# A second copy of the split q and k, one read of each projection by ScalarE, and both parts made by GpSimd

## Chip, cores and metric

One core of one Trainium2 chip runs the kernel. The metric is device time in microseconds (us), the median of several executions. A profile is of one execution. Engines are named as in the profile: PE is TensorE (PEld its weight loads), DVE is VectorE, ACT is ScalarE, POOL is GpSimd, SP is SyncE, and SPq the queue from which SyncE issues DMAs.

## What is computed

A transformer block over x of 8 batches x 512 positions x 256 features, in float32, with a condition vector per batch that shifts and scales both layer norms:

```python
t_attn = t_emb @ wt_attn + bt_attn
shift_a, scale_a = jnp.split(t_attn, 2, axis=-1)
xn = _layernorm(x, ln1_w, ln1_b) * (1.0 + scale_a[:, None, :]) + shift_a[:, None, :]
q = (xn @ wq + bq).reshape(B, S, H, hd).transpose(0, 2, 1, 3)      # H = 16, hd = 16; k and v likewise
scores = jnp.einsum('bhqd,bhkd->bhqk', q, k) / math.sqrt(hd)
attn = jax.nn.softmax(scores, axis=-1)
out = jnp.einsum('bhqk,bhkd->bhqd', attn, v).transpose(0, 2, 1, 3).reshape(B, S, D)
x = residual + (out @ wo + bo)
xn = _layernorm(x, ln2_w, ln2_b) * (1.0 + scale_f[:, None, :]) + shift_f[:, None, :]
x = x + (jax.nn.gelu(xn @ w1 + b1, approximate=False) @ w2 + b2)   # hidden width 1024
```

## The kernel before

Each engine runs its own instruction stream, and semaphores join them. Matrix products take their operands in a reduced float32 form (float32r). So that nothing is lost, an operand is split into a high part, rounded to that form, and a low part, the rest; a product is hi x hi + hi x lo + lo x hi.

**Batches, steps, tiles.** Attention runs first, batch after batch (loops over `i`, with batch 0, batch 7 and a tail written out), then the MLP, batch after batch. In attention a batch is four steps, g = 0 to 3, and a step handles one unit of four heads. A step is 16 tiles, t = 0 to 15. In tile t of step s TensorE computes one score tile of unit s (`scores`, 128 x 512, L908), whose row maximum VectorE takes at once (`neg_max`, L727, straight from PSUM), and one tile of unit s − 2 with the maximum already subtracted (`shifted`, L923), of which ScalarE takes the exponential (`probs`, L470). `shifted` has two banks, so tile t waits for the exponential of tile t − 2; `scores` has three, so a tile waits for the maximum of about three tiles before. After tiles 2, 6, 10 and 14 TensorE multiplies four finished `probs` tiles with the values, eight matmuls into `pv` (L896).

**Work put between the tiles.** After every fourth tile TensorE does one piece of other work, in PSUM bank `work`, in an order written out by hand (`project`): after tiles 8 and 12 of step 0 the q and k projections for the second half of the batch's heads, after tiles 0 and 4 of step 1 the value projections, after tiles 8 and 12 of step 1 the transposes of the next batch's normalised input, after tiles 8 and 12 of step 2 the q and k projections for the first half of the next batch's heads, and in step 3 the output projection of the batch before. All six matmuls of a q or k product are at L823. ScalarE's stream has the matching reads behind the same tiles (`take_qk`, `take_v`, `take_x`, `take_attn`), between two exponentials. Each engine works strictly in its written order, so a read that must wait holds up the exponentials behind it.

**The split of q and k.** `take_qk(b, n)` has n = 0, 1 for q and k of the first half of the heads (step 2 of the batch before), and n = 2, 3 for the second half (step 0). It reads the product from PSUM twice: L431 writes it rounded into `q_hi` or `k_hi`, L433 writes it in full into `q_lo` or `k_lo`. GpSimd's `split_qk` (L339) then subtracts the high part from the full one, in place, and raises `qk_lo_ok`. There is one `q_hi`, `q_lo`, `k_hi`, `k_lo` for both halves of the heads, so before it writes, `take_qk` waits on `stack_in` until both units that are cut from the old contents have been loaded.

**The stacks.** SyncE copies the parts by DMA into `q_stack` and `k_stack`, with rows as the score products want them: `load_stacks` issues twelve DMAs for a unit, six for q (hi, hi, lo, two each), then six for k (hi, lo, hi). It runs for unit s + 1 when step s begins, since the slot comes free with the last `shifted` tile of unit s − 3, and asks for `qk_lo_ok` ahead of the q loads and again ahead of the k loads. Behind it, in the same queue, come the two loads of the row maxima (`load_max`).

**GpSimd's stream** in a batch: `inverse_root` of the next batch, the splits n = 2 and 3, `add_bo` (L333, adds the output bias to the residual), `place_values` (L352, `v_ones`), the splits n = 0 and 1 of the next batch.

**VectorE's stream** has, beside the maxima, in step 0 the statistics and, behind tiles 12 to 15, the four normalised tiles of the next batch (`xhat`, L582, 128 x 256, SBUF to SBUF), in step 1 the low parts of the modulated input (`xm_lo`, L599).

Of the kernel before, what the change touches and what calls it, by code (L numbers as in the profile page):

```python
# [5 lines left out]
F32 = mybir.dt.float32  # L6
F32R = mybir.dt.float32r
ALU = mybir.AluOpType
# [3 lines left out]
P = 128  # L12
# [4 lines left out]
def cond_transformer_block(nc, x, cond, ln1_w, ln1_b, ln2_w, ln2_b, wq, bq, wk, bk, wv, bv, wo, bo,  # L17
# [21 lines left out]
    B, S, D = x.shape  # L39
# [19 lines left out]
    with ExitStack() as ctx:  # L59
        def sb(name, shape, dt=F32):  # L60
            return ctx.enter_context(nc.sbuf_tensor(name, shape, dt))

        def sem(name):
            return ctx.enter_context(nc.semaphore(name))
# [14 lines left out]
            pass  # L79
        at_hi, at_lo = sb("at_hi", [P, C, S // 2], F32R), sb("at_lo", [P, C, S // 2], F32R)  # L80
        xm_hi, xm_lo = sb("xm_hi", [P, C, S], F32R), sb("xm_lo", [P, C, S], F32R)
        q_hi, q_lo = sb("q_hi", [P, S], F32R), sb("q_lo", [P, S])
        k_hi, k_lo = sb("k_hi", [P, S], F32R), sb("k_lo", [P, S])
        pv_sb = sb("pv_sb", [P, S])
        attn = sb("attn", [P, T, D])
        v_next = sb("v_next", [P, T, D])
# [4 lines left out]
        recip = sb("recip", [P, T, G])  # L91
        stats = sb("stats", [P, T, 6])
        mean_var = sb("mean_var", [P, T, 2])
        rstd, eps, expo = sb("rstd", [P, T]), sb("eps", [P, T]), sb("expo", [P, T])
        n_vec = 4 * C + C + 2 * 2 * C + FT
        vec_cols = sb("vec_cols", [P, n_vec + 2 * C])
        cond_cols = sb("cond_cols", [P, C, B])
# [60 lines left out]
        pv_sb_ok, at_hi_ok, v_next_ok = sem("pv_sb_ok"), sem("at_hi_ok"), sem("v_next_ok")  # L158

        var_eps_ok, rstd_ok, resid_ok, v_ok = sem("var_eps_ok"), sem("rstd_ok"), sem("resid_ok"), sem("v_ok")  # L160
        qk_lo_ok = sem("qk_lo_ok")

        bn2_ok, stats2_ok, xhat2_ok = sem("bn2_ok"), sem("stats2_ok"), sem("xhat2_ok")
        var_eps2_ok, rstd2_ok = sem("var_eps2_ok"), sem("rstd2_ok")
# [86 lines left out]
        @block.sync  # L251
        def _(sp):
            sp.dma_start(resid[:, 0, :, :], x_v[:, 0, :].rearrange("p (t d) -> p t d", t=T)).then_inc(x_in[0], 16)
            sp.dma_start(cond_rows, cond).then_inc(cond_in, 16)
            for name, v, n in vectors:
                sp.dma_start(attn[at[name]:at[name] + n, 0, 0:P],
                             v.rearrange("(n p) -> n p", p=P)).then_inc(vec_in, 16)
            sp.dma_start(attn[0:C, 1, 0:P], bq.rearrange("(n p) -> n p", p=P)).then_inc(qk_rows_in, 16)
            sp.dma_start(attn[C:2 * C, 1, 0:P], bk.rearrange("(n p) -> n p", p=P)).then_inc(qk_rows_in, 16)
            for n, w in ((2, wv), (3, wo)):  # L260
                sp.dma_start(w_raw[:, n, :, :], w.rearrange("(c p) f -> p c f", p=P)).then_inc(raw_vo_in, 16)
            sp.dma_start(bo_bc[:, :], bo.rearrange("(a d) -> a d", a=1).to_broadcast([P, D])).then_inc(bc_in, 16)
            sp.dma_start(b2_bc[:, :], b2.rearrange("(a d) -> a d", a=1).to_broadcast([P, D])).then_inc(bc_in, 16)
            sp.dma_start(w1_raw, w1.rearrange("(c p) f -> p c f", p=P)).then_inc(mlp_in, 16)
            sp.dma_start(w2_raw, w2.rearrange("(f p) d -> p f d", p=P)).then_inc(mlp_in, 16)
            sp.dma_start(resid[:, 1:4, :, :],
                         x_v[:, 1:4, :].rearrange("p b (t d) -> p b t d", t=T)).then_inc(x_in[1], 16)

            def batch(i):
                for g in range(steps(i)):  # L270
                    u = UB * i + g + 1
                    slot, m = (g + 1) % UB, ((g + 1) % UB) // 2
                    if live(u, UNITS):
                        load_stacks(u, slot, i if g + 1 < UB else i + 1, m)
                    if live(u - 2, UNITS):
                        load_max(u - 2, (g - 1) % UB)
                    if isinstance(i, int) and (i, g) == (0, 2):
                        sp.wait_ge(bias_ok, 3)
                        sp.wait_ge(w_lo_ok, 4)
                        sp.dma_start(resid[:, 4:B, :, :],  # L280
                                     x_v[:, 4:B, :].rearrange("p b (t d) -> p b t d", t=T)).then_inc(x_in[2], 16)

            def load_stacks(u, slot, b, m):
                split, freed = [4 * b + 2 * m + 1, 4 * b + 2 * m + 2], TILES * (u - UB + 1)
                if not isinstance(u, int):
                    split, freed = [sp.to_reg(n) for n in split], sp.to_reg(freed)
                wait(sp, shifted_ok, freed)
                qh, kh = q_hi[:, :].bitcast(F32), k_hi[:, :].bitcast(F32)
                for stack, parts, count in ((q_stack, (qh, qh, q_lo), split[0]),
                                            (k_stack, (kh, k_lo, kh), split[1])):  # L290
                    wait(sp, qk_lo_ok, count)
                    for n, part in enumerate(parts):
                        for e in range(2):
                            row, head = HALF * e + HD * n, HALF * (slot % 2) + PAIRS * HD * e
                            sp.dma_start(stack[row:row + HD, slot, :, :].bitcast(F32),  # L295
                                         part[head:head + PAIRS * HD, :]).then_inc(stack_in[slot % 2], 16)

            def load_max(u, slot):
                wait(sp, m_lo_ok, u + 1)
                for n, part in enumerate((m_hi, m_lo)):  # L300
                    sp.dma_start(q_stack[K_A + n:P:HALF, slot, :, :].bitcast(F32),
                                 part[:, :].bitcast(F32)).then_inc(max_in[slot % 2], 16)

            sp.wait_ge(consts_ok, 1)
            load_stacks(0, 0, 0, 0)
            over_batches(sp, batch)
# [7 lines left out]
        def _(pool):  # L314
# [2 lines left out]
            pool.affine_select(out=ident[:, :], in_=ident[:, :], compare_op=ALU.not_equal, fill=1.0, base=0,  # L317
                               pattern=[[-1, P]], channel_multiplier=1).then_inc(ident_ok, 1)
            pool.memset(expo[:, :], -0.5)
            pool.memset(eps[:, :], EPS).then_inc(ident_zero, 1)  # L320
            pool.wait_ge(ident_zero, 2)

# [12 lines left out]
            def split_qk(b, n):  # L335

                hi, lo = ((q_hi, q_lo), (k_hi, k_lo))[n % 2]
                wait(pool, qk_ok, 4 * b + n + 1)
                pool.tensor_tensor(lo[:, :], lo[:, :], hi[:, :].bitcast(F32), ALU.subtract).then_inc(qk_lo_ok, 1)  # L339

            def place_values(b):

# [66 lines left out]
        def _(act):  # L409
# [11 lines left out]
            def take_qk(b, n, bank=work):  # L421

                wait(act, qk_mm, 4 * b + n + 1)
                wait(act, qk_bias_ok, b + 1)
                k = C * (n % 2) + n // 2

                u = UB * b + 2 * (n // 2)
                done = 192 * (u // 2) if isinstance(u, int) else 384 * b + 192 * (n // 2)
                wait(act, stack_in[0], done)
                wait(act, stack_in[1], done)  # L430
                act.activation((q_hi, k_hi)[n % 2][:, :], bank[:, :], ACT.Identity,  # L431
                               bias=qk_bias_now[:, k:k + 1])
                act.activation((q_lo, k_lo)[n % 2][:, :], bank[:, :], ACT.Identity,  # L433
                               bias=qk_bias_now[:, k:k + 1]).then_inc(qk_ok, 1)

            def take_v(b, half):
# [723 lines left out]
```

## Time and profile before

| | us |
|---|---|
| median of 3 executions | 771.13 |
| lowest, highest | 767.8, 772.39 |
| the profiled execution, its own time | 764.58 |
| its span, first to last instruction | 762.8 |

| engine | busy, us | share of the span | instructions |
|---|---|---|---|
| PE | 717.1 | 94% | 4320 |
| PEld | 446.5 | 59% | 4320 |
| DVE | 505.1 | 66% | 965 |
| ACT | 466.6 | 61% | 862 |
| POOL | 214.4 | 28% | 187 |

Attention takes the first 560 us or so of the span, the MLP the rest. The mean granted clock of TensorE was 0.954 of full speed. Matmuls are pipelined and their ends are modelled, so in a timeline the start of an instruction says more than its length. Where an idle time stands in brackets behind an instruction, with an arrow, it is the time that its engine stood idle before it and what ended that.

### The profile page before, as it was taken

The numbers are of one execution on the slowest core, as the hardware profiler recorded it, in microseconds if no ns is written. First come the engines' busy times: TensorE is split into PE (matmuls) and PEld (weight loads), VectorE is DVE, ScalarE is ACT, GpSimd is POOL, SyncE is SP. The second block draws the span as 40 slices with busy tenths as digits, with TensorE's granted clock in tenths as the row PEclk, the third lists the DMA queues.
The fourth block names the chain that finished last, engine by engine and source line by source line (L and its number), as shares of the span: only waits on it lengthen the run. The fifth ranks groups of instructions, "written<-read, shape, count | busy, mean of one in ns | idle before, by whom it ended". The sixth has DMA issues, their size and how long they took to land.

```text
span 762.8 us, 14207 instructions
## 1 busy us (share of the span) xinstructions
PE 717.1 (94%) x4320; PEld 446.5 (59%) x4320; DVE 505.1 (66%) x965; ACT 466.6 (61%) x862; POOL 214.4 (28%) x187
## 2 busy tenths in 40 slices
PE   8999989999899999999989999899999999999997
PEld 8765334445444454444544444444358899999996
DVE  4376689788786878878878687878722564454510
ACT  2313667767775776776777677677784444554442
POOL 2630112103103111210310221020015565556653
PEclk8765999999997999999999799999999999999999
DMA  9321421221121221122211122211000000000001
GB/s 316 98 56 42 150 48 46 58 66 44 42 52 39 63 56 43 42 56 63 50 42 46 39 62 57 50 43 43 3 1 1 28 1 28 27 27 27 20 8 56
DMA packets 25144, 38.95 MB, mean 51 GB/s; under 512 B 6646, under 2 KB 10012, under 8 KB 25116
## 3 DMA queue, kind: packets, MB, share of 16 engines
q1 hardware_dynamic: 22876, 32.82, 16.7%
q10 hardware_dynamic: 2240, 5.77, 1.9%
q8 instruction: 16, 0.26, 0.1%
q14 instruction: 12, 0.10, 0.0%
HBM read 8.67 MB, written 4.19 MB: 17 GB/s over the span
## 4 chain that ended last, share of the span: by engine, by line
PE 68%; SPq 11%; DVE 6%; ACT 5%; issue 5%; DMA 4%; POOL 1%; DVEq 0%; ACTq 0%
PE scores L823 12%; PE work L823 11%; PE shifted L923 11%; SPq L295 10%; PE pv L896 9%; PE shifted L1087 6%; PE scores L908 6%; DVE neg_max L727 4%; DMA k_stack<-k_hi 4%; PE pv L1087 3%; PE scores L1087 3%; ACT probs L470 3%; PE turn L885 1%; PE work L863 1%; ACT q_lo L433 1%
## 5 line engine op out<-in xcount | busy, mean ns | idle before, releaser
L727 DVE TENSOR_REDUCE neg_max<-scores 128x1 f32<-128x512 f32 x512 | 331.9, 683 | 107.2 <-PE scores L908 105.2
L470 ACT ACTIVATE probs<-shifted 128x512 f32<-128x512 f32 x496 | 273.7, 599 | 82.9 <-PE shifted L923 77.1
L923 PE MATMUL shifted<-q_stack,k_stack 50*128 50x512 f32 x496 | 206.5, 475 | 24.8 <-ACT probs L470 23.1
L908 PE MATMUL scores<-k_stack,q_stack 48*128 48x512 f32 x512 | 195.3, 472 | 5.7 <-DVE neg_max L727 3.3
L923 PEld LDWEIGHTS shifted<-q_stack,k_stack 50*128 50x128 f32 x496 | 82.9, 189 | 169.6 <-ACT probs L470 142.6
L896 PE MATMUL pv<-probs,v_ones 128*32 128x512 f32 x1024 | 140.2, 620 | 1.5 <-ACT probs L470 1.5
L402 POOL TENSOR_TENSOR q_stack<-probs,q_stack 128x512 fp32r<-128x512 f32 x64 | 82.8, 1298 | 99.7 <-ACT probs L546 94.6
L543 ACT ACTIVATE q_stack<-scores,b_now 128x512 fp32r<-128x512 f32 x64 | 44.1, 690 | 86.8 <-PE scores L823 86.8
L908 PEld LDWEIGHTS scores<-k_stack,q_stack 48*128 48x128 f32 x512 | 80.8, 192 | 16.1 <-DVE neg_max L727 9.7
L582 DVE TENSOR_SCALAR xhat<-resid,mean_var,rstd 128x256 f32 (+1 forms) x64 | 60.9, 986 | 24.3 <-POOL rstd L328 24.3
L339 POOL TENSOR_TENSOR q_lo<-q_lo,q_hi 128x512 f32<-128x512 f32 x16 | 20.4, 1278 | 116.1 <-ACT q_lo L433 116.1
L326 POOL TENSOR_TENSOR rstd<-mean_var,eps 128x4 f32<-128x4 f32 x16 | 3.2, 200 | 173.2 <-DVE mean_var L573 173.2
L1087 PE MATMUL shifted<-w_hi,q_stack 128*128 128x256 f32 x256 | 51.1, 282 | 0.1
L352 POOL TENSOR_TENSOR v_ones<-v_next,v_ones 128x256 f32<-128x256 f32 x32 | 20.4, 642 | 100.4 <-PE pv L896 95.8
L546 ACT ACTIVATE probs<-scores,b_now 128x512 f32<-128x512 f32 x64 | 43.7, 683 | 0.0
L1087 PEld LDWEIGHTS shifted<-w_hi,q_stack 128*128 128x128 f32 x256 | 41.9, 190 | 1.9 <-POOL q_stack L402 0.6
L823 PE MATMUL scores<-k_stack,w_hi 128*128 128x512 f32 x128 | 40.8, 400 | 1.6 <-DVE k_stack L782 1.6
L896 PEld LDWEIGHTS pv<-probs,v_ones 128*32 128x32 f32 x1024 | 20.3, 109 | 36.9 <-issue 29.8
L431 ACT ACTIVATE q_hi<-work,qk_bias_now 128x512 fp32r<-128x512 f32 x16 | 11.0, 688 | 42.4 <-PE work L823 25.1
L1087 PE MATMUL shifted<-w_lo,q_stack 128*128 128x256 f32 x128 | 36.2, 283 | 0.0
L339 POOL TENSOR_TENSOR k_lo<-k_lo,k_hi 128x512 f32<-128x512 f32 x16 | 20.4, 1276 | 48.3 <-ACT k_lo L433 48.3
L1087 PE MATMUL pv<-w_hi,q_stack 128*128 128x256 f32 x128 | 28.2, 283 | 0.0
(169 smaller groups left out, 1162.5 us busy)
## 6 DMA issues: line engine op xcount, KB each, us to landing
q_stack<-q_hi SPq DMA_DIRECT2D x128, 64.0 KB, 2.3
k_stack<-k_hi SPq DMA_DIRECT2D x128, 64.0 KB, 2.3
q_stack<-q_lo SPq DMA_DIRECT2D x64, 64.0 KB, 2.3
k_stack<-k_lo SPq DMA_DIRECT2D x64, 64.0 KB, 2.2
out_dram<-resid ACTq DMA_DIRECT2D x8, 512.0 KB, 2.6
probs<-in_L_cond_w_dram SPq DMA_DIRECT2D x2, 1024.0 KB, 9.5
resid<-in_x_dram SPq DMA_DIRECT2D x1, 2048.0 KB, 7.8
resid<-in_x_dram SPq DMA_DIRECT2D x1, 1536.0 KB, 15.5
```

Source lines behind the costliest of these rows:

```text
L295: sp.dma_start(stack[row:row + HD, slot, :, :].bitcast(F32), part[head:head + PAIRS * HD, :]).then_inc(stack_in[slot % 2], 16)
L402: pool.tensor_tensor(h_lo[:, f % HB, :], h_full[:, f % HB, :], h_hi[:, f % HB, :].bitcast(F32), ALU.subtract).then_inc(h_lo_ok, 1)
L470: act.activation(probs[:, kt % 2, h, :], ring[t % len(ring)][:, :], ACT.Exp, scale=float(HD) ** -0.5).then_inc(exp_ok, 1)
L543: act.activation(h_hi[:, f % HB, :], scores[f % 2][:, :], ACT.Gelu, bias=b1_now[:, par, f:f + 1]).then_inc(h_hi_ok, 1)
L546: act.activation(h_full[:, f % HB, :], scores[f % 2][:, :], ACT.Gelu, bias=b1_now[:, par, f:f + 1]).then_inc(h_ok, 1)
L582: last = dve.tensor_scalar(xhat[:, t, :], resid[:, one(b), t, :].rearrange("p b d -> p (b d)"), mean_var[:, t, 0:1], rstd[:, t:t + 1], ALU ...
L727: dve.tensor_reduce(neg_max[:, g % 2, col:col + 1], scores[bank_of(TILES * g + t)][:, :], AX.X, ALU.max, negate=True).then_inc(max_ok, 1)
L823: last = pe.matmul(dst, left[a], right[b], start=(k == 0), stop=(k == n - 1))
L896: last = pe.matmul(pv[VW * h:VW * h + VW, :], v_ones[:, kt, VH * (G * unit + h):VH * (G * unit + h) + VW], probs[:, kt % 2, h, :], start=( ...
L908: pe.matmul(scores[bank_of(n)][:, :], q_stack[rows, g, pair, P * qt:P * qt + P], k_stack[rows, g, pair, :], start=True, stop=True).then_in ...
L923: pe.matmul(ring[t % len(ring)][:, :], k_stack[rows, slot, pair, P * kt:P * kt + P], q_stack[rows, slot, pair, :], start=True, stop=True). ...
L1087: last = pe.matmul(acc, (h_hi, h_lo)[a][:, f % HB, P * t:P * t + P], (w2_hi, w2_lo)[b][:, f, :], start=(f == 0 and n == 0 and t % 2 == 0), ...
```

## The change

`q_hi`, `q_lo`, `k_hi` and `k_lo` get a second copy each, one per half of the heads (index `n // 2`, for SyncE `m`). ScalarE reads a product once, into the `lo` tile. GpSimd first makes the high part, by adding a column of zeros with a rounded result, signals `qk_hi_ok`, waits for it, and subtracts as before. ScalarE's wait on `stack_in` now asks for the loads of the same half of the batch before, not for those of the half just before.

```diff
-        q_hi, q_lo = sb("q_hi", [P, S], F32R), sb("q_lo", [P, S])
-        k_hi, k_lo = sb("k_hi", [P, S], F32R), sb("k_lo", [P, S])
+        q_hi, q_lo = sb("q_hi", [P, 2, S], F32R), sb("q_lo", [P, 2, S])
+        k_hi, k_lo = sb("k_hi", [P, 2, S], F32R), sb("k_lo", [P, 2, S])
...
-                qh, kh = q_hi[:, :].bitcast(F32), k_hi[:, :].bitcast(F32)
-                for stack, parts, count in ((q_stack, (qh, qh, q_lo), split[0]),
-                                            (k_stack, (kh, k_lo, kh), split[1])):
+                qh, kh = q_hi[:, m, :].bitcast(F32), k_hi[:, m, :].bitcast(F32)
+                ql, kl = q_lo[:, m, :], k_lo[:, m, :]
+                for stack, parts, count in ((q_stack, (qh, qh, ql), split[0]),
+                                            (k_stack, (kh, kl, kh), split[1])):
                     wait(sp, qk_lo_ok, count)
...
+            pool.memset(zero[:, :], 0.0)
...
                 wait(pool, qk_ok, 4 * b + n + 1)
-                pool.tensor_tensor(lo[:, :], lo[:, :], hi[:, :].bitcast(F32), ALU.subtract).then_inc(qk_lo_ok, 1)
+                hi, lo = hi[:, n // 2, :], lo[:, n // 2, :]
+                pool.tensor_tensor(hi, lo, zero[:, 0:1].to_broadcast([P, S]), ALU.add).then_inc(qk_hi_ok, 1)
+                wait(pool, qk_hi_ok, 4 * b + n + 1)
+                pool.tensor_tensor(lo, lo, hi.bitcast(F32), ALU.subtract).then_inc(qk_lo_ok, 1)
...
-                u = UB * b + 2 * (n // 2)
-                done = 192 * (u // 2) if isinstance(u, int) else 384 * b + 192 * (n // 2)
-                wait(act, stack_in[0], done)
-                wait(act, stack_in[1], done)
-                act.activation((q_hi, k_hi)[n % 2][:, :], bank[:, :], ACT.Identity,
-                               bias=qk_bias_now[:, k:k + 1])
-                act.activation((q_lo, k_lo)[n % 2][:, :], bank[:, :], ACT.Identity,
+                wait(act, stack_in[0], 192 * (2 * b - 1 + n // 2))
+                wait(act, stack_in[1], 192 * (2 * b - 1 + n // 2))
+                act.activation((q_lo, k_lo)[n % 2][:, n // 2, :], bank[:, :], ACT.Identity,
                                bias=qk_bias_now[:, k:k + 1]).then_inc(qk_ok, 1)
```

## Rows read from the trace of the kernel before

**Rows 1.** The page, part 2: granted clock of TensorE in 40 slices, in tenths.

```profile
PEclk8765999999997999999999799999999999999999
```

**Rows 2.** The page, part 4: shares of the chain that ended last, by engine.

```profile
PE 68%; SPq 11%; DVE 6%; ACT 5%; issue 5%; DMA 4%; POOL 1%; DVEq 0%; ACTq 0%
```

**Rows 3.** The chain in order of time: start us, us, what.

```profile
22.97 1.28 POOL q_lo L339
...
51.53 1.79 DVE xhat L582
...
267.93 2.25 DMA k_stack<-k_hi
```

**Rows 4.** The waits: engine, line, waited for: us in total, times, longest us.

```profile
ACT q_hi L431 <- DMA k_stack<-k_hi: 17.3, 11, 2.0
```

**Rows 5.** Timeline of SyncE's queue: start us, us, instruction, count.

```profile
260.93 2.52 SPq L295 DMA_DIRECT2D q_stack<-q_hi  x4
...
308.24 2.52 SPq L295 DMA_DIRECT2D q_stack<-q_hi  x4
```

**Rows 6.** Timeline of ScalarE, step 2 of batch 3.

```profile
270.26 0.69 ACT L431 ACTIVATE q_hi<-work,qk_bias_now 128x512 fp32r<-128x512 f32 x1 [1.75 <-DMA k_stack<-k_hi]
...
271.42 2.34 ACT L470 ACTIVATE probs<-shifted 128x512 f32<-128x512 f32 x4
```

**Rows 7.** Timeline of TensorE, steps 1 and 2 of batch 3.

```profile
259.41 1.07 PE L896 MATMUL pv<-probs,v_ones 128*32 128x512 f32 x8
...
260.41 0.49 PE L923 MATMUL shifted<-q_stack,k_stack 50*128 50x512 f32 x1
...
268.82 0.39 PE L823 MATMUL work<-xm_hi,wq_lo 128*128 128x512 f32 x1
...
270.24 1.06 PE L896 MATMUL pv<-probs,v_ones 128*32 128x512 f32 x8
...
272.07 0.50 PE L923 MATMUL shifted<-q_stack,k_stack 50*128 50x512 f32 x1 [0.76 <-ACT probs L470]
```

**Rows 8.** Timeline of TensorE, steps 0 and 1 of batch 4.

```profile
302.08 1.06 PE L896 MATMUL pv<-probs,v_ones 128*32 128x512 f32 x8
...
303.30 0.50 PE L923 MATMUL shifted<-q_stack,k_stack 50*128 50x512 f32 x1 [0.15 <-ACT probs L470]
...
306.47 1.07 PE L896 MATMUL pv<-probs,v_ones 128*32 128x512 f32 x8
...
307.72 0.49 PE L923 MATMUL shifted<-q_stack,k_stack 50*128 50x512 f32 x1 [0.19 <-ACT probs L470]
...
312.13 0.77 PE L908 MATMUL scores<-k_stack,q_stack 48*128 48x512 f32 x2
```

**Rows 9.** Timeline of VectorE, steps 0 and 1 of batch 4.

```profile
306.98 0.41 DVE L582 TENSOR_SCALAR xhat<-resid,mean_var,rstd 128x256 f32 x1
...
307.90 0.78 DVE L582 TENSOR_SCALAR xhat<-resid,mean_var,rstd 128x256 f32 x1
...
309.20 1.88 DVE L582 TENSOR_SCALAR xhat<-resid,mean_var,rstd 128x256 f32 x1
...
311.66 2.47 DVE L727 TENSOR_REDUCE neg_max<-scores 128x1 f32<-128x512 f32 x4
```

**Rows 10.** Timeline of GpSimd, step 0 of batch 4.

```profile
307.25 1.27 POOL L339 TENSOR_TENSOR k_lo<-k_lo,k_hi 128x512 f32<-128x512 f32 x1 [3.14 <-ACT k_lo L433]
...
308.48 2.44 POOL L333 TENSOR_TENSOR resid<-resid,bo_bc 128x1024 f32 x1
```

**Rows 11.** The v_ones line: ns min/median/max, starts, shapes.

```profile
L352 POOL TENSOR_TENSOR v_ones<-v_next,v_ones x32: 637/642/648, 53.3 to 517.9; 128x256 f32<-128x256 f32 x32
```

**Rows 12.** Timeline of ScalarE, step 0 of batch 4.

```profile
305.91 0.69 ACT L431 ACTIVATE k_hi<-work,qk_bias_now 128x512 fp32r<-128x512 f32 x1 [0.91 <-PE work L823]
```

**Rows 13.** Busy time by stretch: length, engines busy (instructions), clock, DMA share, GB/s.

```profile
201.77:267.93 66.16, 62.48 (x366) 30.61 (x365) 52.15 (x100) 45.79 (x90) 11.29 (x11) 0.92 0.20 49
...
267.93:330.69 62.76, 58.55 (x366) 29.07 (x365) 52.14 (x100) 45.68 (x90) 11.29 (x11) 1.00 0.21 51
```

More of the change, by code:

```diff
@@ L93, in cond_transformer_block @@
         mean_var = sb("mean_var", [P, T, 2])
-        rstd, eps, expo = sb("rstd", [P, T]), sb("eps", [P, T]), sb("expo", [P, T])
+        rstd, eps, expo, zero = sb("rstd", [P, T]), sb("eps", [P, T]), sb("expo", [P, T]), sb("zero", [P, 1])
         n_vec = 4 * C + C + 2 * 2 * C + FT
@@ L160, in cond_transformer_block @@
         var_eps_ok, rstd_ok, resid_ok, v_ok = sem("var_eps_ok"), sem("rstd_ok"), sem("resid_ok"), sem("v_ok")
-        qk_lo_ok = sem("qk_lo_ok")
+        qk_lo_ok, qk_hi_ok = sem("qk_lo_ok"), sem("qk_hi_ok")
         bn2_ok, stats2_ok, xhat2_ok = sem("bn2_ok"), sem("stats2_ok"), sem("xhat2_ok")
```

## Prediction, written before the changed kernel ran

> **What bounds the kernel now.** I read the page first. The clock row of the 40 slices shows three slow stretches: the start, one slice at about 230 us and one at about 420 us [rows 1]. The chain that ended last is TensorE for 68%, but 11% of it is the queue of SyncE and 4% DMA [rows 2], one DMA piece of it at 267.93 [rows 3]: something on the way runs at the speed of the stack loads. The waits say what: ScalarE stood 17.3 us in 11 places in front of the q_hi read, released by the last k_stack load [rows 4].
>
> Then the steps themselves. A batch is four steps g = 0 to 3 of 16 tiles. In steps 0 and 2 ScalarE reads the q projection after tile 8 and the k projection after tile 12. SyncE starts a step's twelve stack loads when the step starts: in step 2 of one batch the first is issued at 260.93, and the last lands at 267.93 + 2.25 = 270.18 [rows 3, 5], 9.3 us after the step began. Only then may q_hi be overwritten. ScalarE, which had been idle for 1.75 us, starts q_hi at 270.26; the q product had left TensorE at 268.82 + 0.39 = 269.21 [rows 6, 7]. The two reads together hold the exponentials back until 271.42.
>
> What does this cost TensorE? After the eight pv matmuls of a tile it normally starts the next shifted product 1.00 us later (259.41 to 260.41), which is the time that the eight need. Behind the q read of step 2 it takes 1.83 us (270.24 to 272.07) [rows 7]. So of 1.75 us of idle ScalarE and a doubled read, only 0.83 us reach TensorE. In step 0 the same pairs are 1.22 us apart behind q (302.08, 303.30) and 1.25 us behind k (306.47, 307.72) [rows 8]: 0.22 and 0.25 us over the normal 1.00. TensorE, not ScalarE, sets the pace everywhere else in these steps.
>
> Last, what runs beside it at the end of step 0. VectorE normalises the next batch there, one xhat after each of the maxima of tiles 12 to 15, on operands in SBUF. Behind tiles 13, 14 and 15 it takes 0.41, 0.78 and 1.88 us for one and the same shape [rows 9]. I call them xhat 13, 14 and 15. Xhat 14 starts at 307.90 and ends at 308.68, 0.16 us behind the end of GpSimd's k_lo (307.25 + 1.27); xhat 15 starts at 309.20 and ends at 311.08, 0.16 us behind the end of add_bo (308.48 + 2.44) [rows 9, 10]. So xhat cannot run while a GpSimd operation runs, and gets in where one operation gives way to the next, even when they follow each other at once. The maxima (PSUM) do not show this.
>
> **The change part by part.** *ScalarE's wait.* It now asks for the loads of the batch before, which are more than a step old. The 1.75 and 1.16 us go. *ScalarE's second read* goes, 32 times; it occupies 0.58 us each (q_hi 270.26 to the exponentials at 271.42 is two) [rows 6]. In step 2 the q read can start at 269.25 and end by 269.94, so the next shifted product is limited by the pv matmuls alone: 0.83 us gained. The k read, one instead of two, gains the 0.25 us of the step-0 row; I take it for step 2 too. Step 2 gains 1.08 us, step 0 would gain 0.47.
>
> *GpSimd's added copy.* No such add stands in the trace. Its operands are one row in SBUF and one broadcast column. The nearest rows are the v_ones product with a broadcast operand, 642 ns for half as many elements, so 1.28 us, and the subtraction k_lo itself, 1.27 [rows 10, 11]. Both ends agree; I take 1.28, with 0.08 us for the wait on qk_hi_ok between the two. From the end of the product to the end of GpSimd's part before: two reads and one operation, k_hi at 305.91 to 308.52, 2.61 us [rows 10, 12]. After: 0.69 + 0.08 + 1.28 + 0.08 + 1.28 = 3.41. The split is ready 0.8 us later, relative to the product. Who waits? SyncE's loads for the next step: six of q at some 0.63 us each (four take 2.52), then k, at +3.8 us. Step 1 begins at 308.24 before and some 0.5 us earlier now [rows 5]; k's split is ready at 309.10 (below), at about +1.4. Hidden. add_bo and the v_ones products behind it have several us to spare. If that cover were gone, each step with a split would be longer by 0.8.
>
> *The lock on xhat.* Here it is not hidden. In step 0 everything up to the k read is 0.22 us earlier, so the read starts at 305.69 [rows 12]. GpSimd then runs hi 306.46 to 307.74, lo 307.82 to 309.10, add_bo 309.06 to 311.50: five us without a pause, against 307.25 to 310.92. VectorE: xhat 13, which was free (306.98, 0.41 us), wants to start at 306.76, meets hi, and ends at 307.90. A maximum (0.61 us net; four take 2.47) brings xhat 14 to 308.43; it meets lo and ends at 309.26. The next maximum, then xhat 15, which meets add_bo and ends at 311.66 instead of 311.08. Two maxima later, at 312.93 instead of 311.66 + 0.67 = 312.33, TensorE may write the score of tile 4 of step 1, for which it stood ready at about 312.65 before and about 312.2 now [rows 8, 9]. So instead of gaining 0.47 us, step 0 loses 0.27.
>
> The Trainium skill has this as a rule (SBUF — State Buffer, the shared port pair): the pair is an exclusive lock for a whole instruction, and the loser starts about 115 ns behind the end of the other. By that xhat would end 0.115 + 0.33 behind GpSimd and not 0.16, step 0 would lose about 0.56 us, and the six batches 1.7 us more; the rows show 0.16 and I stay with it.
>
> *The start.* q_lo of batch 0 lies on the chain [rows 3]: one read less (−0.59) and an operation more (+1.36) put the first loads 0.75 us later. The last xhat of batch 0 is on the chain as well, for 1.79 us [rows 3]; GpSimd is through 0.8 us later there.
>
> **The sum.** Batches 1 to 6: 6 x (0.27 − 1.08) = −4.9. Batch 0: +0.75 + 0.8, and −0.47 in its step 2, where ScalarE waited for the product and not for a load. Batch 7 has only step 0 and no xhat: −0.47. Together −4.3 us, of a profiled execution of 764.6 (span 762.8): 760.3. The median of the runs shown is 771.1, 6.5 above that execution; a batch with slow clock lasts 66.16 us against 62.76 [rows 13], so 3.4 us per slow stretch, and I read the difference as about two more of them. The forecast for a median is 771.1 − 4.3 = 766.8, a change of 0.6%.
>
> **The rivals.** (A) The lock is absorbed: TensorE has enough to do at the head of step 1 that the later xhat costs nothing. Then step 0 gains its 0.47: 6 x −1.55 = −9.3, and with +0.75 − 0.47 − 0.47 it is −9.5: 761.6. For it: the maximum is needed only 0.3 us sooner than it comes. Against: that maximum (312.33) already comes as TensorE is about to need it (312.65), and it moves 0.6 us later while TensorE moves 0.5 us earlier.
>
> (B) Slower. xhat doesn't get in between hi and lo, since they are two halves of one split with only a wait between them. Then xhat 13 waits for lo (309.26), xhat 14 for add_bo (311.66), the maximum of tile 15 ends at 312.27, and the first pv matmuls of step 1 start behind it; the score of tile 4 is written some 1.5 us late, not 0.27. Six batches: 6 x (1.5 − 1.08) = +2.5, batch 0 +0.75 + 1.5 − 0.47, batch 7 −0.47: +3.8, 774.9. It decides from where step 0 loses more than about 1.0 a batch. Against: xhat 14 got in between k_lo and add_bo without a gap between them [rows 9, 10].
>
> (C) ScalarE is the bound. Then every us of it counts: 17.3 + 32 x 0.58 = 35.9, 735.2. Against: TensorE's pairs above, 1.00 us apart where ScalarE is in time, and less than 0.9 us over it where it is not ScalarE does.
>
> (D) The clock. Two of seven batches run into a slow stretch, at the head of step 0, where no projection fills TensorE. The change does not touch that stretch but shifts when each batch reaches it. None of them gives −6.8 us, two more give +6.8 beside the −4.3: 760.0 or 773.6.
>
> **How the numbers follow.** The forecast 0.5; A 0.18; B 0.12; C 0.03; D 0.17 (0.05 down, 0.12 up). A change under about 1% is about what a measurement of this kernel can't tell from none: 7.7 us. The forecast, most of A's half, B and most of D stay within it. Faster by over 1%: C, the share of A with a fast clock, D down, and a tenth of the forecast's share: 0.22. Slower by over 1%: B or the forecast with slow stretches on top: 0.12. Within: 0.66. The range goes from A with a slow stretch less (758) to B (775).
>
> **What would show it.** ScalarE no longer waits for a DMA in front of q_lo; 32 reads fewer. SPq and DMA leave the chain. Behind the q read of step 2 the pair pv to shifted is 1.0 us apart. GpSimd has 32 more operations of 1.28 us. Two or three xhat per batch are stretched, the last ending about 0.16 us behind add_bo, and the wait of TensorE's scores for neg_max at the head of step 1 grows. A batch without a slow stretch lasts 62.0 us instead of 62.8. Wrong if TensorE gains where I see it at its own pace (C), or if a lock costs more than a boundary (B).

## The result, and the profile after

| | us |
|---|---|
| before, median (4 executions) | 771.12 |
| changed, median (4 executions) | 751.75 |
| changed, lowest and highest | 751.48, 753.85 |
| ratio of changed to before | 0.9761, 95% interval 0.9726 to 0.9796 |
| the profiled execution, its own time | 751.60 |
| its span | 749.8 |

The change makes the kernel 2.4% faster. Forecast were 766.8 us, 0.6%, and a range of 758 to 775: the time lies outside it. A second comparison on another chip, below, gives 1.75%, with an interval from 1.1% to 2.6%.

The page of the changed kernel: span; busy time by engine; granted clock in 40 slices; the chain by engine.

```profile
span 749.8 us, 14206 instructions
...
PE 708.9 (95%) x4320; PEld 441.9 (59%) x4320; DVE 509.4 (68%) x965; ACT 447.0 (60%) x830; POOL 247.7 (33%) x220
...
PEclk9655799999999999999999999999999999999999
...
PE 78%; DVE 10%; issue 4%; ACT 4%; SPq 1%; POOL 1%; DMA 1%; DVEq 1%; ACTq 0%
```

ScalarE has 32 instructions less, GpSimd 33 more (the 32 added operations and the zero column). The queue of SyncE and the DMA are off the chain: 1% each, from 11% and 4% [rows 2]. VectorE took their place, 10% from 6%. And the slow slices at 230 and 420 us [rows 1], in which TensorE was granted half its clock (1.2 of 2.4 GHz), are gone, which nothing in the change asks for.

The waits of the changed kernel still name a DMA in front of ScalarE's read:

```profile
ACT q_lo L434 <- DMA k_stack<-k_hi: 11.0, 12, 1.0
```

That is not so, as timelines show, ScalarE's and SyncE's, step 2 of batch 4:

```profile
327.89 0.69 ACT L434 ACTIVATE q_lo<-work,qk_bias_now 128x512 f32<-128x512 f32 x1 [0.88 <-DMA k_stack<-k_hi]
```

```profile
325.79 1.23 SPq L296 DMA_DIRECT2D k_stack<-k_hi  x2
```

and, of TensorE, the last matmul of the q product:

```profile
327.32 0.39 PE L824 MATMUL work<-xm_hi,wq_lo 128*128 128x512 f32 x1
```

The second of these two DMAs is issued at about 326.4 and takes some 2.2 us to land, so it lands at about 328.6, and the read has begun at 327.89, 0.18 us behind the end of the product (327.32 + 0.39). The read waited for the product; a landing nearby got the credit.

**Where the time went, by steps.** The first load of a step is issued when the step begins, so SyncE's timeline gives the length of every step. In batches 2 to 6 they repeat to 0.03 us wherever TensorE has its full clock:

| a batch at full clock, us | step 0 | step 1 | step 2 | step 3 | batch |
|---|---|---|---|---|---|
| before | 16.09 | 15.46 | 16.08 | 15.15 | 62.79 |
| changed | 15.38 | 16.26 | 14.76 | 15.11 | 61.51 |

So a batch gains 1.28 us where 0.81 were forecast. The two profiled spans differ by 13.0 us: batch 1 gained 2.2 (63.10 to 60.94), batches 2, 4 and 5 3.8, batches 3 and 6 9.6 (of 66.14 and 66.48, of which 2.6 are the change and 7.0 the slow clock that they no longer have), batch 7 and what follows 1.1 (278.60 to 277.50), the first load came 0.9 earlier, and batch 0 lost 4.6 (68.02 to 72.65).

**Step 2.** Timeline of TensorE in the changed kernel, batch 4, as [rows 7]:

```profile
328.75 1.06 PE L897 MATMUL pv<-probs,v_ones 128*32 128x512 f32 x8
329.74 0.50 PE L924 MATMUL shifted<-q_stack,k_stack 50*128 50x512 f32 x1
...
330.09 0.40 PE L924 MATMUL shifted<-q_stack,k_stack 50*128 50x512 f32 x1
```

and of the kernel before, the line behind the last of [rows 7]:

```profile
272.56 0.49 PE L923 MATMUL shifted<-q_stack,k_stack 50*128 50x512 f32 x1
```

The first shifted product now comes 0.99 us behind the pv matmuls, as forecast (1.83 before). But the second follows it after 0.35 us, where it took 0.49 (272.07 to 272.56), and the product after that came 0.42 behind it before, 0.32 now: a late read keeps both banks of shifted late. The k product of step 2 starts 1.07 us earlier in its step, not 0.83.

**Step 0.** Timelines of the changed kernel, batch 4: VectorE, GpSimd, TensorE.

```profile
302.14 0.89 DVE L583 TENSOR_SCALAR xhat<-resid,mean_var,rstd 128x256 f32 x1
...
303.55 0.85 DVE L583 TENSOR_SCALAR xhat<-resid,mean_var,rstd 128x256 f32 x1
...
304.92 1.88 DVE L583 TENSOR_SCALAR xhat<-resid,mean_var,rstd 128x256 f32 x1
```

```profile
301.84 1.04 POOL L342 TENSOR_TENSOR k_hi<-k_lo,zero 128x512 fp32r<-128x512 f32 x1 [1.74 <-ACT k_lo L434]
302.96 1.29 POOL L344 TENSOR_TENSOR k_lo<-k_lo,k_hi 128x512 f32<-128x512 f32 x1
304.21 2.43 POOL L335 TENSOR_TENSOR resid<-resid,bo_bc 128x1024 f32 x1
```

```profile
307.45 0.49 PE L909 MATMUL scores<-k_stack,q_stack 48*128 48x512 f32 x1 [0.16 <-DVE neg_max L728]
308.12 0.49 PE L909 MATMUL scores<-k_stack,q_stack 48*128 48x512 f32 x1 [0.18 <-DVE neg_max L728]
```

The three xhat end at 303.03, 304.40 and 306.80. GpSimd's three operations end at 302.88, 304.25 and 306.64: each xhat ends 0.15 or 0.16 us behind the one that it met. TensorE now waits for the maxima of tiles 0 and 1 of step 1, where it writes the scores of tiles 3 and 4; forecast was the wait at tile 4. The pv matmuls behind tile 14 of step 0 and tiles 2 and 6 of step 1, kernel before (the first of them is in [rows 8]) and changed kernel:

```profile
311.13 1.06 PE L896 MATMUL pv<-probs,v_ones 128*32 128x512 f32 x8
...
315.20 1.06 PE L896 MATMUL pv<-probs,v_ones 128*32 128x512 f32 x8
```

```profile
301.63 1.07 PE L897 MATMUL pv<-probs,v_ones 128*32 128x512 f32 x8
...
305.80 1.06 PE L897 MATMUL pv<-probs,v_ones 128*32 128x512 f32 x8
...
310.92 1.06 PE L897 MATMUL pv<-probs,v_ones 128*32 128x512 f32 x8
```

Against the start of step 0 its pv matmuls behind tile 14 are 0.47 us earlier than before the change, those behind tile 2 of step 1 0.96 us earlier, and those behind tile 6 of step 1 0.09 us later (14.32, 18.98, 23.05 us behind the start of step 0 at 292.15, and 13.85, 18.02, 23.14 behind the one at 287.78). The lock takes back 1.05 us, all that step 0 had gained.

### The profile page after: what moved, and what is told of

The parts are those of the page before. It is cut to its first block, busy times and chain, and to the rows that moved or that the text cites. A ratio compares the mean times of both kernels' runs of the same rounds, so it can differ in the third digit from the quotient of the medians.

```text
span 749.8 us, 14206 instructions
## 1 busy us (share of the span) xinstructions
PE 708.9 (95%) x4320; PEld 441.9 (59%) x4320; DVE 509.4 (68%) x965; ACT 447.0 (60%) x830; POOL 247.7 (33%) x220
## 4 chain that ended last, share of the span: by engine, by line
PE 78%; DVE 10%; issue 4%; ACT 4%; SPq 1%; POOL 1%; DMA 1%; DVEq 1%; ACTq 0%
PE pv L897 13%; PE shifted L924 13%; PE work L824 13%; PE scores L824 12%; PE scores L909 7%; PE shifted L1088 6%; DVE neg_max L728 5%; PE pv L1088 3%; PE scores L1088 3%; ACT probs L471 3%; PE turn L886 2%; DVE xhat L583 2%; PE work L864 1%; PE pv L966 1%; SPq L296 1%
## 5 line engine op out<-in xcount | busy, mean ns | idle before, releaser
L924 PE MATMUL shifted<-q_stack,k_stack 50*128 50x512 f32 x496 | 199.4, 465 | 16.7 <-ACT probs L471 15.7
L909 PE MATMUL scores<-k_stack,q_stack 48*128 48x512 f32 x512 | 197.3, 473 | 8.2 <-DVE neg_max L728 4.9
L924 PEld LDWEIGHTS shifted<-q_stack,k_stack 50*128 50x128 f32 x496 | 81.4, 186 | 153.6 <-ACT probs L471 135.0
L897 PE MATMUL pv<-probs,v_ones 128*32 128x512 f32 x1024 | 137.2, 608 | 1.5 <-ACT probs L471 1.5
L583 DVE TENSOR_SCALAR xhat<-resid,mean_var,rstd 128x256 f32 (+1 forms) x64 | 64.7, 1045 | 24.3 <-POOL rstd L330 24.3
L342 POOL TENSOR_TENSOR q_hi<-q_lo,zero 128x512 fp32r<-128x512 f32 x16 | 16.6, 1038 | 94.3 <-ACT q_lo L434 94.0
L434 ACT ACTIVATE q_lo<-work,qk_bias_now 128x512 f32<-128x512 f32 x16 | 11.0, 688 | 34.4 <-PE work L824 23.4
L1088 PE MATMUL scores<-w_hi,q_stack 128*128 128x256 f32 x128 | 28.1, 282 | 0.0
```

Source lines behind the costliest of these rows:

```text
L583: last = dve.tensor_scalar(xhat[:, t, :], resid[:, one(b), t, :].rearrange("p b d -> p (b d)"), mean_var[:, t, 0:1], rstd[:, t:t + 1], ALU ...
L897: last = pe.matmul(pv[VW * h:VW * h + VW, :], v_ones[:, kt, VH * (G * unit + h):VH * (G * unit + h) + VW], probs[:, kt % 2, h, :], start=( ...
L909: pe.matmul(scores[bank_of(n)][:, :], q_stack[rows, g, pair, P * qt:P * qt + P], k_stack[rows, g, pair, :], start=True, stop=True).then_in ...
L924: pe.matmul(ring[t % len(ring)][:, :], k_stack[rows, slot, pair, P * kt:P * kt + P], q_stack[rows, slot, pair, :], start=True, stop=True). ...
L1088: last = pe.matmul(acc, (h_hi, h_lo)[a][:, f % HB, P * t:P * t + P], (w2_hi, w2_lo)[b][:, f, :], start=(f == 0 and n == 0 and t % 2 == 0), ...
```

## The experiments

The length of a batch at full clock separates what the change does from what the clock does. All of these are from one profile each, with the steps as above:

| kernel, a batch at full clock, us | step 0 | step 1 | step 2 | step 3 | batch |
|---|---|---|---|---|---|
| two copies alone | 15.90 | 15.46 | 15.20 | 15.15 | 61.70 |
| one read alone | 15.36 | 16.26 | 15.25 | 15.11 | 61.98 |
| two copies, two reads, added operation | 15.89 | 15.80 | 15.19 | 15.44 | 62.32 |
| changed, without the added operation | 15.36 | 16.34 | 14.75 | 15.06 | 61.51 |
| changed, add_bo late | 15.38 | 15.09 | 14.76 | 15.11 | 60.34 |
| before, add_bo late | 16.10 | 15.35 | 16.08 | 15.14 | 62.67 |

### The second copy alone

```diff
--- changed
+                act.activation((q_hi, k_hi)[n % 2][:, n // 2, :], bank[:, :], ACT.Identity, bias=...)
                 act.activation((q_lo, k_lo)[n % 2][:, n // 2, :], bank[:, :], ACT.Identity, bias=...)
...
-                pool.tensor_tensor(hi, lo, zero[:, 0:1].to_broadcast([P, S]), ALU.add).then_inc(qk_hi_ok, 1)
-                wait(pool, qk_hi_ok, 4 * b + n + 1)
```

> The second copy alone: ScalarE no longer waits for the loads, but still reads every product twice, and GpSimd only subtracts, as before. A batch without slow clock lasts 62.8 us in the kernel before and 61.5 in the changed one. Theory (TensorE takes only what is left of a late read): the q read of step 2 starts at once and its two reads end about when TensorE is through its pv matmuls, so step 2 gains some 0.9 us and step 0 some 0.3, and the lock on xhat stays as it was: a batch of 61.6 us, as short as that of the whole change. Rival (the second read is what cost the time): a batch of 62.2 or more. Clock: if a slow stretch depends only on when a batch starts, 0 to 4 of them may appear here in batches 1 to 6; if it is the wait for the loads that lets the clock fall, none appears, as in the changed kernel.

Measured: median 754.02 us (752.68 to 758.52) beside 768.90 for the kernel before; ratio 0.9852 (0.9781 to 0.9922). A batch lasts 61.70 us: 1.09 of the 1.28 us come from the wait alone. Step 2 gains 0.88 and step 0 0.19 (0.9 and 0.3 expected). One slow stretch came, in batch 6, in a kernel without the wait for the loads; so it is not that wait that lets the clock fall.

### One read alone

The kernel before, with L431 taken out, and GpSimd's two operations as in the change, on one copy.

> The other part alone: one copy, so ScalarE still waits for the loads, but reads once, and GpSimd makes both parts. Theory: step 2 gains about 1.1 us (each read occupies 0.58 us less, and TensorE was waiting for it), step 0 gains 0.9 before the lock on xhat gives about 1.05 back: a batch of 61.7 us. Rival (the wait for the loads was the cost, the second read was hidden): a batch of 62.8 us or more, as the lock costs 1 us. Clock: if the wait for the loads lets it fall, 2 or more slow stretches in batches 1 to 6, as before; if it depends only on when a batch starts, any number.

Measured: median 763.29 us (757.38 to 765.33), ratio 0.9923 (0.9885 to 0.9961). A batch lasts 61.98 us, and one slow stretch came, in batch 4. ScalarE still waits for the load in step 2:

```profile
269.96 0.69 ACT L434 ACTIVATE q_lo<-work,qk_bias_now 128x512 f32<-128x512 f32 x1 [1.75 <-DMA k_stack<-k_hi]
```

Step 2 gains 0.83 and step 0 0.73 us, and step 1 gives 0.80 back. The second read was not hidden, and the rival with the lock as a pure loss is out. The two parts overlap: 1.09 alone and 0.81 alone make 1.28 together. In step 2, 0.88 and 0.83 alone make 1.32 together, for either lets the exponentials behind the q read start earlier; in steps 0 and 1, where the lock takes back, a gain of 0.19 and a loss of 0.07 make a loss of 0.09.

### The changed kernel with add_bo late

```diff
--- changed
-                    add_bo(i)
                     place_values(i)
+                    add_bo(i)
```

> The changed kernel with add_bo moved behind the v_ones products, so that it does not run while VectorE normalises. Theory (the lock gives back 1.05 us a batch in step 0, and add_bo carries most of it): the last xhat of step 0 takes 0.4 us instead of 1.87, the score of tile 4 of step 1 no longer waits for neg_max, a batch of 60.5 to 60.8 us, and 745 us in all. Rival (TensorE has other work there): a batch stays at 61.5 us. The clock is as uncertain as in the others.

Measured: median 745.28 us (744.58 to 748.40), ratio 0.9722 (0.9661 to 0.9782), against 753.18 for the changed kernel on the same chip. The last xhat and TensorE's two scores, timelines of this kernel:

```profile
301.44 0.40 DVE L583 TENSOR_SCALAR xhat<-resid,mean_var,rstd 128x256 f32 x1
```

```profile
303.31 0.73 PE L909 MATMUL scores<-k_stack,q_stack 48*128 48x512 f32 x2
```

No wait is left there, though xhat 13 and 14 still meet hi and lo (0.89 and 0.85 us), and a batch lasts 60.34 us, 1.17 less than the changed one and a little less than expected. One slow stretch came, in batch 6 of the profiled execution, the 748.40. This is the fastest version of the study. What the lock costs through add_bo's place is shown: 1.17 us a batch.

### The changed kernel once more

> The changed kernel once more, beside the others on one chip. Theory (its batches keep in step with whatever sets the clock, 61.5 us apart, and all of them miss it): 751.5 to 754 us with no slow stretch in batches 1 to 6. Rival (chance from run to run): other executions show one to four slow stretches, 755 to 766 us.

Measured, without an edit, in this second comparison: median 753.18 us (749.99 to 754.41), ratio 0.9825 (0.9757 to 0.9892), so that a gain of 2% is not clear here. Batches of 61.47 to 61.52 us, no slow stretch behind batch 0. The kernel before ran between 763.37 and 774.41 beside it: 11 us apart in 13 executions, where the changed one spreads over 4.4 in four.

### Filled steps: the kernel before, and the changed one

Both with this, ahead of the line `if t % G == 0: project(i, g, t)`:

```diff
+                        if g == 0 and 1 <= t <= 7 and not (isinstance(i, int) and i in (0, B)):
+                            pe.matmul(work[:, 0:P], ident[:, :], ident[:, :], start=True, stop=True)
```

> The kernel before with seven small matmuls that nobody reads, 128 x 128 into the idle bank work, one behind each of the tiles 1 to 7 of step 0 (batches 1 to 7). Every slow stretch seen so far in batches 1 to 6, with the load wait or without, lies at the head of step 0, where no projection stands between the tiles. Theory (it is the thin stream of matmuls there that lets the clock fall): no slow stretch in batches 1 to 6, a batch of 62.8 to 63.5 us, and the median 3 to 10 us below the kernel before. Rival (the clock falls at its own times, whatever TensorE does): slow stretches stay, and the median is 0 to 5 us above.

> The changed kernel with the same seven matmuls. It had no slow stretch in batches 1 to 6 in two profiles. Theory: nothing is left to gain there, the batch is 61.5 us plus what the matmuls cost, 0 to 0.7 us: 751 to 757 us. With this beside the kernel before with the same matmuls, both free of slow stretches, the difference of the two is the pure effect of the change: 6 batches x 1.28 plus what batch 7 gains, 8 to 9 us. Rival (the change itself is worth more than the batches show): a difference of 12 us or more.

Measured: before, filled, median 776.55 us (775.65 to 779.06), ratio to the kernel before 1.0100 (1.0074 to 1.0126); changed, filled, 767.15 (766.99 to 767.33), ratio 0.9973 (0.9952 to 0.9993). The windows of batch 3, first of the one, then of the other (length, busy us of the engines with their instructions, granted clock, DMA share, GB/s):

```profile
234.03:298.68 64.65, 61.49 (x378) 30.99 (x378) 52.15 (x100) 46.14 (x88) 11.31 (x11) 1.00 0.21 50
```

```profile
231.63:295.18 63.55, 61.19 (x378) 30.50 (x378) 52.81 (x100) 43.75 (x84) 15.47 (x15) 1.00 0.21 51
```

The matmuls cost more than expected, 1.9 and 2.0 us a batch, so they are no gain. But neither profile has a slow stretch in batches 1 to 7; the first has a short one behind them, a granted clock of 0.66 from 575 to 580. An estimate of the time at half clock is 2 x (1 − mean granted clock) x span: it gives 54 to 65 us for the four executions of the one, 57 to 60 for those of the other, and 63 to 83 for the kernel before beside them. So nearly freed of the clock the change is worth 776.55 − 767.15 = 9.4 us, a little over the expected 8 to 9 and far from the 19.4 of the medians. The two batches shown differ by 1.10 us, not by 1.28, so the fill is not neutral. Whether it is the fill that kept the clock up is not shown, as the section on the prediction says.

### The changed kernel without the added operation

```diff
--- changed
-                pool.tensor_tensor(hi, lo, zero[:, 0:1].to_broadcast([P, S]), ALU.add).then_inc(qk_hi_ok, 1)
-                wait(pool, qk_hi_ok, 4 * b + n + 1)
...
+            pool.memset(q_hi[:, :, :].bitcast(F32), 0.0)
+            pool.memset(k_hi[:, :, :].bitcast(F32), 0.0).then_inc(qk_hi_ok, 1)
```

> The changed kernel without GpSimd's added operation: q_hi and k_hi stay at zero, so the products with them are missing from the scores. Theory (xhat waits for whatever GpSimd operation runs): the second xhat meets k_lo, the third meets add_bo and waits for its end, the fourth is free, and the last of the four ends only about 0.2 to 0.4 us earlier than with the added operation: a batch of 61.1 to 61.4 us. Rival (the added operation itself costs what step 1 lost, 1.05 us): 60.5 us.

Measured in one execution: 749.95 us, a batch of 61.51 us, not a hundredth off the changed kernel. VectorE and GpSimd in step 0 of batch 4:

```profile
302.13 1.87 DVE L584 TENSOR_SCALAR xhat<-resid,mean_var,rstd 128x256 f32 x1
...
304.52 0.40 DVE L584 TENSOR_SCALAR xhat<-resid,mean_var,rstd 128x256 f32 x1
```

```profile
301.41 2.44 POOL L335 TENSOR_TENSOR resid<-resid,bo_bc 128x1024 f32 x1
```

The xhat met are others, as expected, but the 0.1 to 0.4 us that the theory gave to the operation are not there. Without it add_bo comes earlier and holds xhat 14, the third of the four, and with it the maximum of tile 15, for which TensorE now waits at tile 2 of step 1:

```profile
304.65 0.50 PE L910 MATMUL scores<-k_stack,q_stack 48*128 48x512 f32 x1 [0.92 <-DVE neg_max L729]
```

With it, add_bo holds xhat 15, and TensorE waits at tiles 3 and 4. The two come out alike (step 1 is 0.08 us longer here, step 3 0.05 shorter), so this run does not price the operation; it shows that to leave it out gives nothing back. That add_bo's place is what TensorE pays for is shown by the kernel with add_bo late, where the added operation is in and step 1 lasts 15.09 us.

### The kernel before with add_bo late

The same edit as in the changed kernel.

> The kernel before with add_bo behind the v_ones products. There too the fourth xhat took 1.88 us under add_bo, but TensorE was later, so its score of tile 4 of step 1 did not wait. Theory (a lock costs only where TensorE waits for what is behind it): xhat goes to 0.4 us and the batch stays at 62.7 to 62.8 us. Rival (the lock costs VectorE's time wherever it is): 61.8 us.

Measured in one execution: 775.11 us, a batch of 62.67 us at full clock, 0.12 less than before. Xhat 15 takes 0.40 us:

```profile
319.55 0.40 DVE L582 TENSOR_SCALAR xhat<-resid,mean_var,rstd 128x256 f32 x1
```

The same 1.5 us of VectorE's time were worth 0.12 before the change and 1.17 after it. The whole run was long, with slow stretches in batches 1, 3, 6 and 7 and a start that was 9.3 us longer: step 0 of batch 1 began at 109.4 us, against 100.1 in the kernel before.

### Padded steps 2

```diff
--- changed; the second kernel has 1 <= t <= 5 in place of t in (3, 4)
+                        if g == 2 and t in (3, 4) and not (isinstance(i, int) and i in (0, B)):
+                            pe.matmul(work[:, 0:P], ident[:, :], ident[:, :], start=True, stop=True)
```

> The changed kernel with two small matmuls that nobody reads behind tiles 3 and 4 of step 2 (batches 1 to 7). Step 0, where every slow stretch of batches 1 to 6 begins 2.4 to 2.9 us behind the step's start, is left as it is; only the distance from one step 0 to the next grows. Theory (whether a step 0 meets a fall of the clock is a matter of when it comes, and at 61.5 us apart the step 0s happened to miss it every time): a batch of 61.7 to 62.4 us, and slow stretches come back, 1 to 4 in batches 1 to 6 in some of the executions, so that these lie 3 to 12 us apart. Rival (the changed kernel has something that keeps the clock up): none, all executions within 3 us.

> The same with five matmuls, behind tiles 1 to 5 of step 2. Theory: a batch of 62.5 to 63.3 us, about as long as before the change, and slow stretches in some executions, as before. Rival: none.

Measured: with two matmuls 756.79 us (751.89 to 757.81) and a batch of 61.82, ratio 0.9821 (0.9740 to 0.9902); with five 769.00 us (763.10 to 770.25) and 63.04, ratio 0.9987 (0.9947 to 1.0027). Step 0 was not touched, and the slow stretches are back. Windows of step 0 of batches 2, 4 and 5 in the second kernel:

```profile
167.22:186.46 19.24, 18.40 (x83) 8.42 (x83) 13.37 (x31) 10.85 (x20) 4.76 (x6) 0.73 0.17 42
...
297.16:314.90 17.74, 16.89 (x83) 7.29 (x83) 13.37 (x31) 10.77 (x20) 4.79 (x6) 0.81 0.19 45
362.59:377.98 15.39, 14.17 (x83) 6.66 (x83) 13.27 (x31) 10.65 (x20) 4.78 (x6) 1.00 0.22 52
```

and of batch 6 in the first:

```profile
413.40:431.04 17.64, 16.81 (x83) 7.26 (x83) 13.35 (x31) 10.82 (x20) 4.78 (x6) 0.81 0.19 46
```

The same 83 matmuls take 2.3 or 3.9 us longer with a part of the step at half clock. Five small matmuls a batch cost 1.5 us in the steps, some 11 in all, and 16 in the median, though that of the changed kernel, 753.18, is of another chip: the rest is laid to the clock. The rival that the changed kernel keeps the clock up by itself is out, since its step 0, as it stands, meets slow stretches here and in the kernel with add_bo late.

### Two copies, two reads and the added operation

The changed kernel with ScalarE's first read put back ahead of the second.

> The changed kernel with ScalarE's first read put back, so that it differs from the two-copies-alone kernel (61.7 us a batch) only in GpSimd's added operation. Theory (VectorE's xhat is moved by when GpSimd ends, and TensorE here comes 0.6 us later than in the changed kernel): GpSimd ends 1.1 us later than with two copies alone, and step 1 gives back 0.6 to 1.1 us: a batch of 62.3 to 62.8 us. Rival (the added operation is free, as it was in the changed kernel, where leaving it out changed nothing): 61.7 us.

Measured in one execution: 764.26 us, with a slow stretch in batch 4, and a batch at full clock of 62.32 us, against 61.70 with two copies alone. Here the added operation costs 0.62 us a batch, at the low end of what was expected: 0.34 in step 1, and 0.29 in step 3, which no theory had and which was not followed up. So the operation, which gave nothing back when it was left out of the changed kernel, is not free beside two reads.

## Why the prediction was wrong

The forecast missed by 15.1 us, 766.8 against 751.75. Two steps of it failed.

**The slow stretches, some 10 of the 15 us.** The forecast read the median of before as a profiled execution with two more slow stretches, four in all, and then took all of them over into the changed kernel. That they could go was rival D's lower half, with a chance of 0.05, and D took off only two of the four: 766.8 − 4 x 3.4 = 753.2 would have been near the 751.75. In two profiles of the changed kernel not one is left behind batch 0. The reading of the 6.5 us as two more stretches is not shown either, for the start varies too: step 0 of batch 1 begins at 100.1 us in the profile of the kernel before, the earliest of the thirteen profiles, and at 102.1 to 109.4 in the others.

What TensorE did ahead of a fall does not tell the batches apart. Its first 2.4 us of step 0, kernel before, batch 3 (the clock falls behind this window) and batch 4 (it does not fall):

```profile
226.01:228.41 2.40, 1.81 (x11) 1.08 (x15) 2.32 (x5) 1.86 (x4) 0.00 (x0) 1.00 0.22 55
292.15:294.55 2.40, 1.80 (x11) 1.08 (x15) 2.33 (x5) 1.86 (x4) 0.00 (x0) 1.00 0.22 55
```

and the changed kernel, batch 4:

```profile
287.78:290.18 2.40, 1.82 (x11) 1.08 (x15) 2.32 (x5) 1.86 (x4) 0.00 (x0) 1.00 0.22 55
```

They are alike. Over all the profiles twelve of thirteen falls in batches 1 to 7 lie 2.3 to 3.0 us behind the start of a step 0; the thirteenth lies 13.8 us behind it, in batch 1 of the kernel before with add_bo late. None lies in steps 1 to 3. So it is the place that counts, the thin stretch at the head of step 0, and the moment at which it comes: the pads in step 2 left that place as it was and brought the falls back.

The traces say which moment. In each of them the granted clock changes only at evenly spaced moments, which run on whatever the kernel does. Take the step 0s of batches 2 to 7 in the eleven profiles without filled steps, 66 of them. In twelve, such a moment comes 2.35 to 2.93 us behind the start, and in all twelve the clock falls at it. In the other 54 none comes there, the nearest at 2.21 and 2.96 us, and the clock stays up. (Batch 1 keeps to this less well: one moment 2.53 us behind its start passed without a fall in the kernel before.) Now the lengths matter. A batch of 61.51 us is nearly a whole number of these intervals, so the moment shifts by 0.07 us from batch to batch, from 0.78 to 0.44 us behind the start over batches 2 to 7 in one profile of the changed kernel and from 1.12 to 0.85 in the other, always clear of those 2.35 to 2.93 us. In the kernel before it shifts by 1.34 us a batch at full clock, and meets it in batches 3 and 6. This was read from the traces afterwards, and no run was made to test it; by it, that the changed kernel loses its slow stretches is luck of its batch length and its starting point, and not a property of the edit. The fastest version, 60.34 us a batch, met one.

The filled kernels do not settle whether more matmuls keep the clock up: in their batches 2 to 7 no such moment came at 2.35 to 2.93 us either. The Trainium skill (TensorE: Matmul & The Clock Gate, part 1) tells of a clock gate that follows recent activity, over a window that is free-running, so that the transition point varies from run to run; what is seen here agrees with it, in that alike stretches fall or don't by when they come. By the estimate from the mean clock the kernel before was at half clock for 64 to 89 us in the thirteen executions of the second comparison, the changed one for 55 to 62 in all eight, where its two profiles spend 58 in the start alone.

**The pure effect, 9.4 us measured with filled steps, 4.3 forecast.** The lengths without fill agree: six batches x 1.28, 0.9 more in batch 1, and 1.1 behind batch 6 make 9.7. The mechanism was right in outline, several terms were mis-sized:

- *"limited by the pv matmuls alone: 0.83 us gained"*. The term left out that the second shifted product was late too. Step 2 gained 1.32 us for 1.08, step 0 0.96 for 0.47. Over a batch that is 0.7 us too little.
- *"So instead of gaining 0.47 us, step 0 loses 0.27."* The lock took back 1.05 us (0.74 forecast), from a larger gain: 0.09 lost. Forecast and measurement differ by 0.18 us a batch.
- Both together: 1.28 us a batch for 0.81, 2.8 us over six batches. Batch 1 gained 0.9 more than the others, batch 7 and what follows 1.1 for 0.47.
- *The start*, +0.75 and +0.8, can't be read from these profiles: up to 90 us TensorE spent about 48 us at half clock before and 58 after, and batch 0 is 4.6 us longer. They stay open.

**What held.** ScalarE's wait was for the loads, and TensorE took only part of it: C, which counted all of ScalarE's time, is out, as is B, for xhat got in between hi and lo. Rival A did not happen either, since TensorE does wait at the head of step 1. K's split was in time for its loads. The added operation took 1.04 us, not 1.28; the v_ones row was the wrong neighbour for it, and it made little difference.

**What was wrong in the cause.** For what step 0 loses the forecast held the whole row of GpSimd operations, moved later by the added one. Left out, the added one changed nothing (61.51 us). The loss belongs to add_bo's place and to TensorE's coming earlier: with add_bo out of the way and the added operation still there, the changed kernel loses nothing, 15.09 us in step 1 against 15.46 before the change.

## What to carry to other kernels

When a late producer holds a ring of two buffers, count the delay of the second buffer as well as the first. When an edit makes one engine earlier, look for the operation of another engine that it now meets, and move that one: here a line's place in GpSimd's stream was worth 0.12 us a batch before the change and 1.17 after it. And where a profile shows stretches at half clock that come and go between alike batches, compare kernels by a batch at full clock, widen the range of a forecast by the time of all the slow stretches, in both directions, and don't credit the edit with those that went: here they were half of the 19.4 us.

## What the runs showed of the hardware

- Three VectorE operations on SBUF (0.40 us when free) ended 0.15, 0.15 and 0.16 us behind the GpSimd operation that they met, and got in between two that followed each other within 0.08 us. In the whole trace of the changed kernel all 38 xhat that took over 0.5 us ended 0.148 to 0.154 us behind one. The rule that the prediction takes from the Trainium skill (SBUF — State Buffer, the shared port pair), read as 0.115 us and then 0.33 for the operation, would have had them end at 0.45: the measurement decides against that reading.
- GpSimd adds a broadcast column to 512 elements in 1.04 us, and subtracts two tensors of that size in 1.28.
- The first 90 us of the two profiled executions differ by 10 us in the time at half clock, though the work there is nearly the same.
- A step 0 of batches 2 to 7 fell to half clock in 12 of 66 cases, and in exactly those in which one of the evenly spaced moments of the trace came 2.35 to 2.93 us behind its start. Each fall made the step 1.9 to 3.9 us longer.
